# Blank rows behind each expert's region, written at the end of routing instead of early, with a new ScalarE order and batched register reads

### What is the reference?

```python
x = x + _layernorm(_L1_ffn_ref(_layernorm(x), ...))

def _L1_ffn_ref(hidden_states, gate_w, shared_..., routed_...):
    H, I, E = 128, 256, 32
    x = hidden_states.reshape(-1, h)
    shared_out = _swiglu(x, shared_gate_w, shared_up_w, shared_down_w)
    logits = x @ gate_w
    topk_ids = jnp.argmax(logits, axis=-1)
    scores = jax.nn.sigmoid(jnp.max(logits, axis=-1))[:, None]
    xs = x * scores
    order = jnp.argsort(topk_ids)
    sorted_x = xs[order]
    ...
    return (shared_out + routed_out).reshape(b, s, h)
```

### What was edited?

It touches four things. The early blank stores in unit 8 are gone; instead SyncE and ScalarE each write half of 33 blank blocks of 128 rows, one directly behind the last token of each expert and one behind the buffer, after the tables are made, and wait for them. Tokens are now placed from the very ends of a region, and the formulas for start, origin and tail change with that. In the routing phase ScalarE does the first silu of the shared expert ahead of z_n, the second behind z_n, and copies x into the packed rows after the shared output instead of before it. In the expert phase SyncE reads 16 row numbers at a time instead of 4, and TensorE reads 7 expert numbers every fourth turn instead of 2 numbers in every turn.

```diff
-             nc.sbuf_tensor("tables", [1, 2 * P], I32) as tables, \
+             nc.sbuf_tensor("tables", [1, 2 * P + NE + 1], I32) as tables, \
...
-        blank_out = sem("d_blank_out")
+        tails_in = [sem("d_tails0"), sem("d_tails1")]
...
+        def write_tails(engine, half):
+            mine = (NE + 1 - half + 1) // 2
+            name = mybir.EngineType.Activation if half else mybir.EngineType.SP
+            first = half * (NE + 1 - mine) + 2 * P
+            engine.wait_ge(tables_set, 1)
+            for some in range(0, mine, 8):
+                for start in load_values(nc, name, tables[0:1, first + some:first + min(some + 8, mine)], NROWS):
+                    engine.dma_start(rows[bass.ds(start, P), :], blank[:, :].bitcast(FP32)).then_inc(tails_in[half], 16)
+            engine.wait_ge(tails_in[half], mine * 16)
...
-                    if isinstance(t, int) and t == BLANKS:
-                        sp.wait_ge(consts_in, CONSTS * 16)
-                        regions = rows[0:NROWS, :].rearrange("(j r) f -> r j f", r=ROOM)
-                        every = blank[:, :].bitcast(FP32).unsqueeze(1).to_broadcast([P, NE // 2, ROW])
-                        for edge in (0, ROOM - P):
-                            sp.dma_start(regions[edge:edge + P, :, :], every).then_inc(blank_out, 16)
-                        sp.dma_start(rows[NROWS:NROWS + P, :], blank[:, :].bitcast(FP32)).then_inc(blank_out, 16)
...
             turns(sp, turn, NU, SKEW)
-            sp.wait_ge(blank_out, 48)
+            write_tails(sp, 0)
...
-                    dve.tensor_scalar(region_of[:, :], chosen[:, :], -float(ROOM), float(2 * NE * ROOM + P), ALU.mult, ALU.add).then_inc(start_done, 1)
+                    dve.tensor_scalar(region_of[:, :], chosen[:, :], -float(ROOM), float(2 * NE * ROOM), ALU.mult, ALU.add).then_inc(start_done, 1)
-                    dve.scalar_tensor_tensor(start_of[:, q, :], down[:, :], -float((NE // 2 - 1) * ROOM + 2 * P + 1), region_of[:, :],
+                    dve.scalar_tensor_tensor(start_of[:, q, :], down[:, :], -float((NE // 2 - 1) * ROOM + 1), region_of[:, :],
...
-            link(dve.scalar_tensor_tensor(origin[:, :], bases, float(P), way[:, :], op0=ALU.mult, op1=ALU.mult))
-            link(dve.tensor_tensor(origin[:, :], origin[:, :], tail[:, :], ALU.add))
+            link(dve.tensor_tensor(origin[:, :], bases, way[:, :], ALU.mult))
+            link(dve.scalar_tensor_tensor(origin[:, :], origin[:, :], -float(P), region[:, :], op0=ALU.mult, op1=ALU.add))
...
+            dve.memset(tables[0:1, 2 * P + NE:2 * P + NE + 1], NROWS)
+            dve.tensor_copy(tables[0:1, 2 * P:2 * P + NE], tail[0:1, :])
...
+                if lo <= CHOOSE <= hi:
+                    activate(0)
                 if lo <= ADD <= hi:
                     ...
                 if lo <= CHOOSE <= hi:
-                    activate(0)
+                    activate(1)
                 if lo <= LOGITS <= hi:
                     ...
-                if lo <= CHOOSE <= hi:
-                    activate(1)
-                if lo <= PLACE <= hi:
-                    u = t - PLACE
-                    if at(u - 1):
-                        act.wait_ge(scattered[par], (u - par) * 8 * TILES)
-                    act.copy(packed[:, par, :, D:2 * D], by_tile(x_sb[:, unit_cols(u)]))
...
                 if lo <= PLACE <= hi:
                     u = t - PLACE
+                    if at(u - 1):
+                        act.wait_ge(scattered[par], (u - par) * 8 * TILES)
                     act.wait_ge(shared_done, u + 1)
-                    act.copy(packed[:, par, :, 0:D], by_tile(s_ps[:, :])).then_inc(shared_out, 1)
+                    act.copy(packed[:, par, :, 0:D], by_tile(s_ps[:, :]))
+                    act.copy(packed[:, par, :, D:2 * D], by_tile(x_sb[:, unit_cols(u)])).then_inc(shared_out, 1)
             turns(act, turn, NU, SKEW)
+            write_tails(act, 1)
...
-            load_pass(0)
+            for n, row in enumerate(rows_of(0, SLOTS)):
+                load(n, n, row)
             with sp.Fori(1, NT // SLOTS, 1) as pass_of:
-                load_pass(pass_of)
+                for n, row in enumerate(rows_of(pass_of * SLOTS, SLOTS)):
+                    load(pass_of * SLOTS + n, n, row)
...
-            def expert_at(t):
-                return load_values(nc, mybir.EngineType.PE, tables[0:1, bass.ds(t + P, 1)], NE - 1)[0]
+            experts = []
...
-                if lo <= DOWN <= hi:
-                    down_expert = expert_at(t - DOWN)
-                if lo <= GATE_UP <= hi:
-                    gate_expert = expert_at(t - GATE_UP)
+                n = slot % NUMBERS
+                if n == 0:
+                    experts[:] = load_values(nc, mybir.EngineType.PE, tables[0:1, bass.ds(t + (P - DOWN), NUMBERS + DOWN - GATE_UP)], NE - 1)
+                down_expert, gate_expert = experts[n], experts[n + DOWN - GATE_UP]
```

More of the change, by code:

```diff
@@ L880, in phase_route @@
         EXPERTS_A_TURN = NE // NU
-        CONSTS, BLANKS = 9, 8
+        CONSTS = 9
+        def write_tails(engine, half):
[7 more added lines that the diff above has]
+            engine.wait_ge(tails_in[half], mine * 16)
         @block.sync
@@ L1433, in constants @@
     e = np.arange(NE, dtype=np.float32)
-    line = np.stack([p, -P * p, NE * ROOM - P * p, 0 * p], 1).astype(np.float32)
+    line = np.stack([p, P * p, NE * ROOM - P * p, 0 * p], 1).astype(np.float32)
     token = (p[:, None] + P * np.arange(ALL_TILES)[None, :]).astype(np.uint32)
```

### What did one profiled run look like?

One profiled execution on the slowest core, in us unless ns is written; L12 is line 12 of the kernel. 1 busy time (PEld: TensorE's weight loads), 2 busy tenths in 40 slices (PEclk: granted clock), 3 DMA queues, 4 the chain that ended last, 5 costly groups with the idle time before them and its releaser, 6 DMA issues. The chain is left out here.

```text
span 1109.1 us, 26080 instructions
## 1 busy us (share of the span) xinstructions
PE 883.8 (80%) x6851; PEld 564.2 (51%) x6852; DVE 733.1 (66%) x2381; ACT 615.7 (56%) x1434; POOL 763.6 (69%) x1075
## 2 busy tenths in 40 slices
PE   5577866459999999999999985598889388988891
PEld 1155544335666666666666653456556255555550
DVE  5337888635777777777777773378876267777772
ACT  5524555414666666666666662466655267777771
POOL 6357777756777888878788772657777247776775
PEclk9766697657999999999999995599999699999995
DMA  5000000024444444444444442788512313333320
GB/s 161 4 28 1 0 0 1 0 71 114 131 125 124 126 123 128 133 133 133 132 134 131 127 114 65 233 216 257 166 54 78 115 32 93 85 89 85 88 68 1
DMA packets 113070, 108.03 MB, mean 97 GB/s; under 512 B 13478, under 2 KB 105523, under 8 KB 113010
## 3 DMA queue, kind: packets, MB, share of 16 engines
q1 hardware_dynamic: 105570, 94.22, 30.2%
q0 software_dynamic: 6144, 12.71, 3.4%
q10 hardware_dynamic: 1296, 0.41, 0.2%
HBM read 31.49 MB, written 19.15 MB: 46 GB/s over the span
## 5 line engine op out<-in xcount | busy, mean ns | idle before, releaser
L755 ACT COPY second_sb<-s_ps 128x768 f32<-128x768 f32 x256 | 204.0, 797 | 117.9 <-PE s_ps L640 116.7
L706 DVE TENSOR_TENSOR prod<-s_ps,second_sb 128x768 f32<-128x768 f32 x256 | 232.8, 948 | 12.3 <-ACT second_sb L755 12.3
L737 POOL TENSOR_SCALAR_AFFINE_SELECT prod<-prod 128x512 f32<-128x512 f32 x256 | 162.4, 635 | 42.0 <-DVE prod L706 40.1
L698 DVE TENSOR_TENSOR rot_parts<-job_ps,rot_table 128x512 f32<-128x512 f32 x128 | 88.5, 691 | 125.4 <-PE job_ps L623 125.4
L623 PE MATMUL job_ps<-n_sb,wproj 128*128 (+1 forms) x512 | 154.2, 426 | 9.1 <-DVE rot_parts L698 8.2
L640 PE MATMUL s_ps<-queries,keys 32*128 32x256 f32 (+1 forms) x2048 | 147.7, 306 | 10.8 <-ACT second_sb L755 7.4
L640 PEld LDWEIGHTS s_ps<-queries,keys 32*128 32x128 f32 x2048 | 106.4, 189 | 84.7 <-ACT second_sb L755 64.7
L728 POOL TENSOR_TENSOR rot<-rot_parts 128x256 f32<-128x256 f32 x128 | 93.5, 730 | 62.8 <-DVE rot_parts L698 62.8
L653 PE MATMUL yT_ps<-prod,vpad 128*32 128x256 f32 (+1 forms) x2048 | 114.3, 343 | 12.7 <-POOL prod L737 12.7
L1370 POOL DMA_INDIRECT out<-final,taken x96 | 97.7, 1017 | 26.3 <-issue 26.0
L623 PEld LDWEIGHTS job_ps<-n_sb,wproj 128*128 128x128 f32 x512 | 91.8, 200 | 31.8 <-DVE rot_parts L698 13.4
(11 more groups left out here) (188 smaller groups left out, 1700.3 us busy)
## 6 DMA issues: line engine op xcount, KB each, us to landing
queries<-split SPq DMA_DIRECT2D x192, 128.0 KB, 2.4
keys<-split SPq DMA_DIRECT2D x192, 128.0 KB, 2.4
taken<-expert_rows SPq DMA_DIRECT2D x96, 129.5 KB, 2.1
expert_rows<-blank SPq DMA_DIRECT2D x2, 2072.0 KB, 15.1
x_sb<-in_L_attn_x SPq DMA_DIRECT2D x16, 256.0 KB, 2.9
xT<-n_sb SPq DMA_DIRECT2D x16, 256.0 KB, 2.4
yT<-n_sb SPq DMA_DIRECT2D x16, 256.0 KB, 3.2
w<-in_routed_gate SPq DMA_DIRECT2D x16, 256.0 KB
```

The costliest lines, as they stand in the source:

```text
L698: dve.tensor_tensor(parts[:, (k // 2) % 2, :, :], job_ps[:, :, :], table[:, :, :], ALU.mult).then_inc(job_out, 1)
L706: dve.tensor_tensor(prod[:, (k // 2) % 2, 2 * (k % 2):2 * (k % 2) + 2, 0:TRI], s1_ps[k % 2][:, :, 0:TRI], second[:, k % 2, :, :], ALU.mult ...
L737: pool.affine_select(tile, tile, pattern=[[0, 2 * J], [1, P]], compare_op=ALU.is_ge, fill=0.0, base=0, channel_multiplier=-1).then_inc(mas ...
L755: act.copy(second[:, k % 2, :, :], s2_ps[:, :, 0:TRI]).then_inc(second_out, 1)
```

### How long did it take before?

| what | value |
|---|---|
| time, median of 3 runs | 1110.86 us (1109.83 to 1115.49) |
| the profiled execution's own time | 1110.86 us |
| its span | 1109.1 us |
| busy: PE, DVE, ACT, POOL | 80%, 66%, 56%, 69% |
| routing phase, full loop | about 733 to 860 us |
| expert phase, from its first load | 876.28 us to the end |

### Faster or slower?

Slower: a run takes 3.1% more time than it did.

The changed kernel took 1147.7 us (median; 1145.26 to 1150.26) against 1113.03 us (1109.83 to 1115.49) for the kernel before beside it. The ratio is 1.031, 95% interval 1.027 to 1.035: 3% slower, some 35 us. Its profiled execution has a span of 1148.8 us.

The account below looks back on a forecast made before the run. The hand-over from routing to experts was decisive, with DMA landing of the late tails, not issue rate, binding. Sum: 1110.9 + 12.3 - 0.5 - 2 - 1 = 1119.7; predicted 1119.5 us, between 1113 and 1126.

Parts of the forecast that it names:

- small gains elsewhere: Outside the hand-over: 0.5 us from dropped early blank stores, 2 from the silu order, 1 from TensorE's reads.
- the two other gains: In routing: 0.5 us without the early blank stores, 2 us from the silu ahead of z_n.
- Register reads are hidden, and seven at once give some 1 us at most.: Expert loop: res_ps's matmul waits for VectorE's sum, hiding TensorE's register loads; reading seven at once gives some 1 us at most.
- The tails need 15.6 us, and the first load moves by 12.3.: Hand-over: 4.4 MB of tails at 274 KB a us, unhidden; first expert load moves from 876.28 to about 888.6.
- the prediction had 17.8: Hand-over: tables ready at 866.8 us before the change; tails, with start and last landing, end near 884.6.
- the 4.0 forecast: Hand-over before the change: last scatter landed near 872.2 us by estimate, 4.0 us before the first expert load.
- The early silu gives 2 us while the pipeline fills, the missing early stores 0.5.: Routing: silu cuts GpSimd's 7.3 us wait for z_n by 2, nothing in the full loop; nearby turns gain 0.5.
- The opposite case of the prediction: Expert loop: register loads stretch each turn by 0.15 us, 96 turns give back 14, time 1107; faster 0.08.

### Why was the prediction wrong?

The prediction was 1119.5 us, from plus 12.3 at the hand-over and small gains elsewhere. The direction was right; the measured 1147.7 is 28 us above it and outside its range. The 35 us that the change costs have two causes of nearly equal size. TensorE's reads of seven numbers cost 14 to 18 us (added alone to the kernel before, 1132.3 us against 1114.6; with the single reads put back in the changed kernel, 1133.7 instead of 1147.7, with an expert phase of 233.2 us instead of 251.2). The late tails, blank rows that are stored only after the tables are ready, cost 16 us (alone 1130.6 against 1114.6). They lengthen the hand-over, the time from the ready tables to the first expert load. Of the miss of 28 us, some 19 are the reads, a cost of 18.4 in place of a gain of 1; some 4 are the hand-over, 16.0 instead of 12.3; 2.5 are the two other gains; and 2 are the time before, whose median is 1113.0 with the runs beside the changed kernel and was 1110.9.

1. **"Register reads are hidden, and seven at once give some 1 us at most." This step failed, and it is most of the miss.** The first half was true of the kernel before: two reads of 0.30 us fit a gap of 1.0 us between the issue of the gate and up matmul and the release of the next matmul by VectorE. From it the prediction concluded that the reads could only get cheaper. But one read of several numbers on TensorE has a price that grows with them. The reads took 0.30 us for 1 number, mostly 1.00 for 4, 1.24 for 5 and 1.71 for 7: about 0.235 us for each further number. Eight numbers in single reads over four turns are 2.4 us, spread so that 0.6 stand in each gap; seven in one read are 1.7 us in one gap that holds 1.0. A turn with the read took about 2.85 us where it had been 2.1, and some 24 such turns times 0.77 make the 18.4 us. With 4 numbers in every turn, which nearly fits the gap, the kernel took 1115.0 us against 1113.1, though it then reads more in total; its expert phase was 3.6 us longer. So the length of a single read beyond the gap is what costs.

   The price per number is not the whole of it: with four numbers in every turn, each fourth read began at a table position divisible by four and took 0.34 us, not 1.00. The reads of seven never began at one. What they would take from there was not run.

   In the traces such a read is a TENSOR_LOAD. The Trainium skill, page "Runtime: NRT & Kernel Launch", section "Instruction fetch mechanics", gives about 200 ns for each register of a TENSOR_LOAD even in bulk. That page speaks of registers loaded from HBM; this table lies in SBUF. TensorE's 0.235 us for a further number is near its figure; its 0.34 us for four numbers, and SyncE's 0.30 us for four, are well below it.

2. **"The tails need 15.6 us, and the first load moves by 12.3."** The mechanism was right: nothing runs beside the stores, and the DMA engines bound them. The size was off. Two large early stores with a median landing time of 15.1 us were taken as a rate of 274 KB a us. They landed 10.4 and 19.9 us after their issue; by the longer one the 4144 KB took some 20.5 us, an estimate of 202 KB a us. The 33 tails and the last scatters kept the engines busy for 22 us at 217 GB/s, which is 212 KB a us, and the last of their data moved some 23 us after the tables were ready, where the prediction had 17.8. Some was saved behind them: from there to the first load it was some 2 us, not the 4.0 forecast. In the kernel before the DMA engines had fallen idle by 871.2, so 5 us before its first load. SyncE's last wait in the phase, for TensorE's queue, is 2.2 us where it was 3.7; what shortened it was not tested. The hand-over grew by 16.0 us, from 9.45 to 25.4. Alone, with the old reads and order, the tails grew it by 16.7.

3. **"The early silu gives 2 us while the pipeline fills, the missing early stores 0.5."** The 2 us did not appear. The new order alone took 1115.0 us against 1114.6, a ratio of 1.0015 (0.9995 to 1.0036). In the filling turns the silu itself waited 2.57 us for TensorE with z_n behind it, and GpSimd's wait for z_n, which should have become shorter, was 10.7 us where it had been 7.3. In the full loop the traces bear the step out: GpSimd's gaps between scatters with no wait in them were 22.5 us in the changed kernel beside 21.6, in 56 gaps each. The 0.5 us is under the spread of the runs and was not told apart.

The opposite case of the prediction, that register reads stretch each turn, named the right resource with the sign reversed: it had the reads in the kernel before as the cost and their batching as the relief.

SyncE's sixteen numbers at a time took 0.98 us against 0.52 for the first four before, so 0.5 us at the first load; it was not run alone. The profiled executions also differ by 5.3 us ahead of the ready tables. What the order has of it stays open, as executions with one and the same order differ by 4 us there.

### What carries over to other kernels?

A hidden cost is hidden only up to the length of its gap: before merging small waits into a large one, compare the length of the single large one with the gap, not the sums. Measure that length at the positions that the kernel will read from. Look for the queue's own instructions (register reads) when a matmul starts about 1 us after the engine that the wait names had ended. For work moved behind a point at which all engines must have finished, take its bytes at a rate from a stretch in which that traffic ran alone, and count the whole of it. Where two such transfers overlap, go by the last landing and not by the median.

### What did the runs show of the hardware?

The time of a register read of a table in SBUF goes by how many numbers it takes and by where it begins. TensorE took 0.30 us for one number and 0.235 us for each further one, to 1.71 us for seven. But four numbers took it 0.34 us when they began at a table position divisible by four, in 24 reads, and 1.00 us or a little more from other positions, in 75. SyncE took 0.30 us for four and 0.98 us for sixteen, and all of these began at such positions.

Position also stands in the way of comparing engines. At the same moment, 872.2 us in the changed kernel, SyncE and ScalarE read eight numbers each:

```profile
L76 SPq TENSOR_LOAD <-tables x1: 747/747/747, 872.2 to 872.2; - x1
L76 ACTq TENSOR_LOAD <-tables x1: 2384/2384/2384, 872.2 to 872.2; - x1
```

SyncE's eight begin at position 256, which is divisible by four, and ScalarE's at 273, which is not. Amid the stores the next eight took 1.74 us on SyncE and 3.72 us on ScalarE, from 264 and 281. No run has the two engines read from the same position, so whether the engine itself makes a difference stays open.
